# Transposing a group's maxima in the middle of a later step, and moving one inverse

### What does this kernel compute?

```python
q = _split_heads(hidden_states @ Wq + bq)          # k and v likewise
scores = jnp.einsum('bhqd,bhkd->bhqk', q, k) * scale
probs = jax.nn.softmax(scores, axis=-1)
ctx = jnp.einsum('bhqk,bhkd->bhqd', probs, v)
out = ctx.transpose(0, 2, 1, 3).reshape(b, s, h * d) @ Wo + bo
...
x = x + _layernorm(attention(_layernorm(x)))
fuse = silu((x' @ gate_w) * gate_scale) * ((x' @ up_w) * up_scale)   # x' = _layernorm(x), weights in fp8
x = x + _layernorm((fuse @ down_w) * down_scale)
```

### Which lines change?

The transposition of a group's maxima, which stood behind the four score blocks of step 4g+1, stands in step 4g+2 between its second block and the contexts. The DMA queue's two transfers of the transposed rows go from step 4g+1 to step 4g+2. In every batch but the last, the Exp of the first inverse goes from step 10 to step 13 (behind the second probabilities in place of the fourth), GpSimd's product with it from step 10 to step 13, and its refinement on ScalarE from step 13 to step 15.

```diff
--- before.py
+++ after.py
@@ -291,6 +291,7 @@
 
 
     MAXIMA = NH * T
+    TURN_AT = 2
     XT_AT = (11, 12, 14, 16)
     X_NORM_AT = ((7, 9, 13, 15), (5, 6, 7, 13))
     Y_STATS_AT = (8, 16, 18, 19)
@@ -316,10 +317,10 @@
 
         lo = LEAD + n * T
         out = [(maximum(i % MAXIMA), b + i // MAXIMA) for i in range(lo, lo + T) if b + i // MAXIMA < B]
-        if lo % (GH * T) == 0:
+        if n % T == TURN_AT:
             later, g = divmod(lo // (GH * T) - 1, G)
             if b + later < B:
-                out.append((("t", g), b + later))
+                out.insert(min(2, len(out)), (("t", g), b + later))
         if n in XT_AT and b < B - 1:
             out.append((("x", XT_AT.index(n)), b + 1))
         if n >= STEPS - T and b == B - 1:
@@ -554,7 +555,7 @@
                         fill(b + later, g)
                 if n % 8 == 1 and b * O + n // 8 and not (last and n > 1):
                     contexts_together(b * O + n // 8 - 1)
-                if n % T == 1:
+                if n % T == TURN_AT:
                     later, g = divmod(n // T + 1, G)
                     if b + later < B:
                         max_rows(b + later, g)
@@ -737,7 +738,7 @@
                 if n == (0 if b else 6) and not last:
                     moments("in", b + 1)
                     inverse_std("in", b + 1)
-                if n == (12 if last else 10):
+                if n == (12 if last else 13):
                     times_reciprocal(b * O, 0)
                 if n == 17:
                     normalise(b * O, 0, side_at[("o", T - 1), b] + 1 if b else None)
@@ -891,8 +892,8 @@
                 if before:
                     side_high(before[1], before[0], side_at[before])
                 inverted = {2: b * O - 1, 12 if last else 10: b * O, 20: b * O + 1, 28 if last else 26: b * O + 2}.get(n, -1)
-                turned = {2: b * O - 1, 12 if last else 10: b * O, 21: b * O + 1, 28 if last else 26: b * O + 2}.get(n, -1)
-                refined = {3: b * O - 1, 13: b * O, 22: b * O + 1, 29 if last else 27: b * O + 2}.get(n, -1)
+                turned = {2: b * O - 1, 12 if last else 13: b * O, 21: b * O + 1, 28 if last else 26: b * O + 2}.get(n, -1)
+                refined = {3: b * O - 1, 13 if last else 15: b * O, 22: b * O + 1, 29 if last else 27: b * O + 2}.get(n, -1)
                 act.wait_ge(pv_done, PV0 + b * STEPS + n - 1)
                 for j in range(GH):
                     act.wait_ge(st_full, b * (GH * STEPS) + GH * n + j + 1)
@@ -901,7 +902,7 @@
                         invert(inverted, inverted % O)
                     if j == 1 and refined >= 0:
                         refine(refined, refined % O)
-                    if j == 3 and turned >= 0:
+                    if j == (1 if n == 13 else 3) and turned >= 0:
                         invert_back(turned)
                 if n in XT_AT and not last:
                     turned_high(b + 1, XT_AT.index(n))
@@ -1317,10 +1318,14 @@
                     for j in range(2 * u, 2 * u + 2):
                         score(b, n, j)
                         if beside:
-                            rot_item(items[j][1], items[j][0])
+                            rot_item(items[0][1], items[0][0])
+                            items = items[1:]
+                    if beside and items and items[0][0][0] == "t":
+                        rot_item(items[0][1], items[0][0])
+                        items = items[1:]
                     if u == 0 and b * STEPS + n:
                         contexts(*divmod(b * STEPS + n - 1, STEPS))
-                for item, of in items[beside:]:
+                for item, of in items:
                     rot_item(of, item)
                 for c in range(lo, hi):
                     side_piece(side_at[(what, i), later], later, (what, i), c)
```

### What does the profiler show before the change?

The page is one execution under the profiler, slowest core; times in us unless marked ns, Lnnn a source line. Parts: engine busy times, 40 slices in busy tenths (PEclk is TensorE's granted clock), DMA queues, the critical chain, the costliest instruction groups (busy, mean ns, idle before and its releaser), DMA issues.

```text
span 1522.0 us, 23407 instructions
## 1 busy us (share of the span) xinstructions
PE 1468.8 (97%) x8304; PEld 563.6 (37%) x8304; DVE 1025.3 (67%) x1817; ACT 906.7 (60%) x1642; POOL 790.0 (52%) x783
## 2 busy tenths in 40 slices
PE   5999999999999999999999998899999999999995
PEld 2222222222222222222222222355555555555553
DVE  5888888888888888888888788443452525445243
ACT  5487878887887887887887877622222222222221
POOL 3365856866766766766776644432322323233232
PEclk9999999999999999999999999999999999999998
DMA  6223223323323333333332326312012010112010
GB/s 170 74 70 96 56 80 99 97 80 99 96 81 97 100 81 95 100 83 90 97 90 62 95 73 182 101 29 70 28 66 73 29 56 28 56 43 87 10 56 28
DMA packets 95532, 118.00 MB, mean 78 GB/s; under 512 B 23988, under 2 KB 54708, under 8 KB 95412
## 3 DMA queue, kind: packets, MB, share of 16 engines
q1 hardware_dynamic: 95416, 116.51, 27.0%
HBM read 52.45 MB, written 21.50 MB: 49 GB/s over the span
## 4 chain that ended last, share of the span: by engine, by line
PE 82%; DVE 4%; ACT 3%; POOL 3%; SPq 3%; issue 3%; DMA 1%; DVEq 0%; POOLq 0%; ACTq 0%
PE ring L1588 22%; PE side L1162 18%; PE contexts L1246 12%; PE down_sums L1602 11%; PE scores L1230 9%; PE maxima_scores L1207 5%; DVE maxima L1005 2%; ACT probs L899 1%; PE maxima_scores L1215 1%; SPq L480 1%; PE ring L1570 1%; SPq L486 1%; PE maxima_scores L1219 1%; PE down_sums L1162 1%; DVE y L996 1%
## 5 line engine op out<-in xcount | busy, mean ns | idle before, releaser
L1005 DVE TENSOR_REDUCE maxima<-maxima_scores 128x1 f32<-128x512 f32 x1024 | 656.5, 684 | 139.2 <-PE maxima_scores L1207 138.3
L899 ACT ACTIVATE probs<-scores 128x512 f32<-128x512 f32 x1024 | 553.8, 599 | 152.7 <-PE scores L1230 148.3
L1438 POOL TENSOR_TENSOR fuse_low<-fuse,fuse_high 128x512 fp32r<-128x512 f32 x96 | 137.8, 1436 | 362.1 <-ACT fuse_high L1466 362.1
L1230 PE MATMUL scores<-q_stack,k_stack 64*128 64x512 f16 x1024 | 313.4, 382 | 5.4 <-ACT probs L899 4.7
L1207 PE MATMUL maxima_scores<-k_stack,q_stack 64*128 64x512 f16 x1024 | 311.4, 383 | 4.9 <-DVE maxima L1005 2.4
L1246 PE MATMUL contexts<-probs,v_around_ones 128*32 128x512 f32 x2048 | 272.7, 604 | 4.4 <-ACT ctx_raw L841 1.7
L1528 DVE SCALAR_TENSOR_TENSOR fuse<-ring,up_scale,gate 128x512 f32<-128x512 f32 x96 | 72.0, 750 | 303.9 <-PE ring L1588 291.2
L1466 ACT CAST fuse_high<-fuse 128x512 fp32r<-128x512 f32 x96 | 59.4, 619 | 258.7 <-PE down_sums L1602 234.9
L1230 PEld LDWEIGHTS scores<-q_stack,k_stack 64*128 64x128 f16 x1024 | 61.4, 94 | 332.5 <-ACT probs L899 255.6
L1602 PE MATMUL down_sums<-down_q,fuse_high 128*128 128x512 f32 x380 | 164.7, 433 | 0.0
L1588 PE MATMUL ring<-xT_high_ffn,gate_q 128*128 128x512 f16 x384 | 147.5, 384 | 2.4 <-DVE xT_low_ffn L1014 2.4
(11 more groups left out here) (228 smaller groups left out, 2175.5 us busy)
## 6 DMA issues: line engine op xcount, KB each, us to landing
q_stack<-qkT SPq DMA_DIRECT2D x192, 64.0 KB, 2.0
k_stack<-qkT SPq DMA_DIRECT2D x192, 64.0 KB, 2.0
x_rows<-in_L_attn_hidden_states SPq DMA_DIRECT2D x8, 1024.0 KB, 5.4
x_residual<-in_L_attn_hidden_states SPq DMA_DIRECT2D x32, 256.0 KB, 3.1
middle_rows<-y SPq DMA_DIRECT2D x32, 256.0 KB, 3.2
x_rows_ffn<-middle_rows SPq DMA_DIRECT2D x8, 1024.0 KB, 5.5
x_residual_ffn<-middle_rows SPq DMA_DIRECT2D x8, 1024.0 KB, 7.9
out_rows<-y_ffn SPq DMA_DIRECT2D x32, 256.0 KB, 2.2
```

Of the source, the lines that this page charges most:

```text
L899: act.activation(probs[:, n % 2, j, :], work[(b * (GH * STEPS) + GH * n + j) % RING][:], ACT.Exp, scale=float(D) ** -0.5).then_inc(p_full, 1)
L1005: dve.tensor_reduce(maxima[:, g % 2, at:at + 1], bank[:], AX.X, ALU.max).then_inc(rot_free, 1)
L1230: mm = pe.matmul(work[i % RING][:], k_st[half, s, c * P:c * P + P], q_st[half, s, :], start=True, stop=True)
L1438: pool.tensor_tensor(fuse_l[:, f % 2, :], fuse[:, f % 2, :], fuse_h[:, f % 2, :].bitcast(F32), ALU.subtract).then_inc(fl, 1)
```

### How long did it take before?

| what | before |
|---|---|
| time, median of 3 runs | 1524.34 us (1521.86 to 1524.42) |
| profiled execution: its time, its span | 1523.99 us, 1522.0 us |
| TensorE matmul busy | 1468.8 us, 97% of the span |
| VectorE, ScalarE, GpSimd busy | 1025.3, 906.7, 790.0 us |
| chain that ended last, share by engine | PE 82%, DVE 4%, ACT 3%, POOL 3%, SP queue 3% |
| transposition of maxima (L1219), 64 times | 0.277 us each |
| rows of maxima, two transfers each, issue to landing | 2.0 us (median) |

### Faster or slower?

New time over old: 1.0036, so close to no change.

The changed kernel takes 1530.00 us (median of 5 runs, 1525.86 to 1530.96); the kernel before took 1523.35 us beside it (5 runs, 1521.86 to 1524.42). The ratio is 1.0036, 95% interval 1.0025 to 1.0048: slower by about 6 us. The profiled execution took 1530.0 us with a span of 1528.0 us.

The account below looks back on a forecast made before the run. TensorE, busy 97% of the span, was taken as the bound in the attention part. The terms -5.5 - 1.5 + 1.5 + 7 + 3 + 1 gave about +5.5 us, so 1530 us, 8 times in 10 between 1519 and 1540.

Parts of the forecast that it names:

- late rows: First scores of groups on TensorE wait for rows of maxima: 7 us at step 24, 3 at step 8, 1 more.
- the transposition: TensorE's waits for VectorE before it mostly go, 5.5 us won; 1.5 us lost as step 14's x block waits.
- the moved inverse: Moved Exp and refinement free ScalarE in step 10, worth perhaps 1.5 us.
- step 24: Rows land at 491.4, needed at about 490.4: TensorE stands 1.0 us, in seven batches 7 us.
- step 8: Rows land at 431.6, step begins at 431.47: TensorE stands 0.2 to 0.5 us in eight batches, 3 us.
- steps 28 and 0: Rows of maxima at these steps come out about even, up to 2 us; 1 us in the sum.
- waits behind VectorE: TensorE before transpositions, bank not yet freed: about 5.5 us in the whole kernel, most of it to go.
- a block of x that waits at step 14: The transposition's new middle place makes the x block of step 14 wait a little, 1.5 us in all.
- The rival forecast: Rows still land in time as fill and denominators move up; only removed waits count, 1518 us; chance of faster 0.25.

### Why was the prediction right, and which of its terms were not?

The forecast was 1530 us, 1519 to 1540, slower with a chance of 0.58; the kernel takes 1530.00 us against 1523.35 us. The main cause was the one named: the transfers of the transposed maxima go out a step later on the DMA queue, behind four denominator transfers of 2.5 us, and the first score of a group waits for them. With nothing but that order changed in the kernel before, the time was 1529.45 us in place of 1523.83 us (1.0038, 1.0025 to 1.0051), with 7.6 us of waits for these rows; the changed kernel has 7.1 us of them, the kernel before none that the profile lists. By the lengths of steps (from one step's contexts to the next's in TensorE's timeline) they make its profile 6.1 us longer: 3.5 us in batches 1 to 6, 0.5 us at step 8 of batch 0 and 2.1 us at step 20 of the last batch. That the sum hit is partly luck, since its terms were off in both directions: late rows were put at 11 us, the transposition at a gain of 4 us where it won nothing, the moved inverse at 1.5 us where it won 3.5 us, and lower clock at nothing.

**The late rows.** Forecast was 7 us at step 24 (1.0 us in each of seven batches), 3 us at step 8 and 1 us at steps 28 and 0. The step lengths of batches 1 to 6 give 1.59, 0.42 and 1.53 us. Two readings made the first two too large. The forecast took the timeline of one batch for all of them: that was batch 3 (counted from 0), where step 24 became 0.60 us longer, but in batches 1 to 7 it became 0.24, 0.01, 0.60, 0.71, 0.02, 0.01 and 0.00 us longer, and step 8 became longer in batches 0 and 4 alone (0.52 and 0.44 us). And the time at which the second transfer lands was too late: it was put 2.0 us behind its start, 489.4 + 2.0; it started at about 489.3 (488.70 and half of 1.15 us), and the score ran at 490.98 us, 1.7 us later. The 2.0 us, given as the rows' own in the table of before, is the trace's median for the denominators and the fills of the stack; for the rows it has none.

Missing was the last batch, where the rows stand behind the contexts of an odd group and a load of the second part's weights: 2.92 us in one wait, and 2.08 us on step 20. With the queue's order alone changed in the kernel before, that step is 1.61 us longer and the rest of the batch is unchanged. With the former order put back in that batch alone the changed kernel took 1526.32 us (1.0018, 1.0008 to 1.0027), 3.7 us less, but by its step lengths the batch stayed as long (3.05 us over the kernel before in place of 3.15), because later steps lost what step 20 won; the rest of its profile's gain lies outside the batches.

**The transposition.** Forecast was a gain of 5.5 us, because waits behind VectorE go, less 1.5 us for a block of x that waits at step 14. The waits went: steps 14 and 18 are 0.28 us shorter each, 3.39 us in six batches; the block of x shows as 0.15 us at step 15. What failed is the silent assumption that the transposition itself costs the same in both places. In its old place the projection follows and it takes 0.11 us; in the middle of a step the contexts follow and it takes 0.21 us. The 0.1 us in each of six other steps makes 3.84 us in the same batches, so nothing was won. With the transposition in the middle of the step before (4g+1), the rows on time from 150 to 900 us and the inverse moved, the kernel still took 1527.73 us, 1.0024 (1.0014 to 1.0033) of the kernel before.

**The moved inverse.** Forecast was 1.5 us; with the inverse moved alone the kernel takes 1520.36 us against 1523.83 us (0.9982, 0.9971 to 0.9992), a gain of 3.5 us. Most of it sits at step 12 (1.88 us in six batches) and at steps 10 and 12 of batch 0 (1.0 us). From 150 to 900 us the listed waits for probabilities fall by only 1.0 us (1.9 to 0.9 us); that the modelled ends of matmuls hide the rest is likely, not shown.

**What was not forecast.** In the profile of the changed kernel some more stretches have the granted clock at its lower level of 1.2 GHz. In batch 0 the slice from 116 to 120 us shows 0.58 after and 1.00 before, and step 17, in which it lies, is 1.41 us longer. What TensorE did ahead of it was nearly the same in both, two waits behind VectorE, the longer 0.66 us. In the last batch the clock is down right behind the 2.92 us wait (0.61 from 937.7 to 941.3 us; step 21 is 0.85 us longer), and at the start of the second part it is down for longer (0.58 from 977 to 984 us after, 0.75 from 972.3 to 979 us before). The two rows of that slice (us, busy, granted clock, DMA share, GB/s), first after, then before:

```profile
116.00:120.00 4.00, 4.00 (x20) 0.58 0.34 81
```

```profile
116.00:120.00 4.00, 3.57 (x28) 1.00 0.34 80
```

Over the timed runs the mean granted clock was 0.991 with the change (5 runs) and 0.9925 without it (24 runs beside the experiments). What brings the stretch in batch 0 about stays open: the changed kernel with the former order in the last batch alone has it too (0.79 from 112 to 120 us), and so has the one with the transposition in step 4g+1, whose rows are on time there (0.79); the one with the former order throughout has not (1.00).

**Is it only the order of the queue?** No. With the former order put back in the changed kernel, so that from 150 to 900 us no score waited for the rows, it still took 1529.15 us (1.0028, 1.0018 to 1.0039). The queue then stood still for the later transposition (52.9 us of waits from 150 to 900 us, against 24.1 us with the change and 34.3 us before), the odd group's softmax denominators behind it came late, ScalarE stood 15.8 us, against 4.4 and 7.4 us, before the inverse that reads them in step 2, and TensorE stood for ScalarE in steps 3 and 4, 4.69 us in six batches. So the loss comes from moving the transposition and its transfers to a later step, and of the two orders tried neither avoids it; the order decides who waits. That the queue has little room there fits the kernel after, in which it issues for 15.8 of the 16.2 us from 398.09 us on. The Trainium skill says on its page "DMA: Bandwidth & Descriptors", section "Anatomy of one DMA — SWDGE (gpsimd) path", that a wait for a semaphore takes place on the issuing sequencer and not in the DMA engines; the page says it of the GpSimd path. On the sync engine's queue the trace agrees: the four denominator transfers behind the waiting rows went out some 2.5 us later in the step, at 411.48 us in place of 408.15 us in a step that starts 0.87 us later.

The rival forecast, that the rows would still land in time and the kernel take 1518 us, would have needed a transposition without the extra 0.1 us as well: with hardly a wait for the rows left it took 1527.73 and 1529.15 us in the two kernels above.

### What carries over to other kernels?

When work is moved later in a step to take a wait away, follow what it produces to its next reader, through the queue that carries it and the transfers that stand in front of it there; here half a step was enough to make the next reader wait in several batches. Change the order of an in-order queue with care: a transfer that waits holds up all behind it, so a fix for one reader can be a wait for another. Before a small matmul is moved, compare its cost next to its old and its new neighbours in the timeline, as 0.1 us in every group can eat the wait that it removes.

### What did the runs show of the hardware that was not expected?

A matmul costs more where the shape of the array in use changes. In the changed kernel two scores start 0.23 us apart (469.13 to 469.36), a score and the transposition behind it 0.30 us (469.36 to 469.66), the transposition and the contexts 0.21 us; in the kernel before the transposition and a projection 0.11 us. The Trainium skill, page "TensorEngine Tiling (Array Packing)", section "Key Properties", says that a change of the tiling mode drains TensorE. The trace agrees, at 0.07 to 0.1 us for a change from or to the scores (64*128) and the contexts (128*32). The loads of the weights show the same: that of the projection runs beside the transposition, 0.11 us before its matmul, and that of the contexts starts only with them.

```profile
481.92 0.10 PEld L1162 LDWEIGHTS side<-wv_high,xT_high 128*128 128x128 f16 x1
```

```profile
469.87 0.16 PEld L1247 LDWEIGHTS contexts<-probs,v_around_ones 128*32 128x32 f32 x8
```

That the shape is the reason is read from such pairs; no run changed it alone.

A transfer of the rows holds the sync engine's queue for 0.58 us and one of the denominators for 0.62 us (1.15 us for two, 2.48 us for four), though the denominators land only 2.0 us (median) after their issue. The rows go out as soon as the four in front are issued (426.81 + 2.48 us, then 429.34 us); it was this issue time, and not their landing, that made the rows late.
